# Moving the zero fills of a dispatch buffer to the head of the router stage, and three weight loads ahead of a store

### What does this kernel compute?

```python
x = x + L0_conv(_ln_c(x))                      # token mixer over 24x24 images, batch 8, 128 channels
t = x.reshape(8, 576, 128)
t = t + L0_ffn(_ln_t(t))                       # 8 experts, top 2, one shared expert   <- the change acts here
x = t.reshape(8, 24, 24, 128)
x = x + L1_conv(_ln_c(x))                      # self attention over 576 tokens of an image
t = x.reshape(8, 576, 128)
t = t + L1_ffn(_ln_t(t))                       # 16 experts, top 1, with a capacity    <- reads the dispatch rows

def L0_ffn(x, ...):                            # n = 4608 tokens, E = 8, H = 64
    shared = (silu(x @ shared_gate) * (x @ shared_up)) @ shared_down
    probs = softmax(x @ router)
    scores, idx = top_k(probs, 2)
    combine = zeros((n, E)).at[arange(n)[:, None], idx].set(scores)
    y = (silu(x @ W_gate[e]) * (x @ W_up[e])) @ W_down[e]       # for every e
    return shared + einsum("ne,end->nd", combine, y)

def L1_ffn(x, ...):                            # capacity = int(1.2 * n / 16)
    buf = zeros((16, capacity, 128)).at[route, pos].set(x)       # the dispatch rows
    y = buf @ expert_w.T + expert_b
    return where(keep, y[route, pos], x) * route_prob
```

### Which lines change?

The memset of the zero rows moves from the ninth pair unit to the start of the block, on GpSimd. All seven zero fills are issued at once when it is done, ahead of the first store of weights, and no longer between the spreads of the chunks 4 to 10. The spreads of the chunks 3 and 4 are issued ahead of the late store of weights (that of chunk 2 already was); the wait for that store's landing stays ahead of the spread of chunk 5.

```diff
--- before.py
+++ after.py
@@ -641,6 +641,9 @@
 
         def router_gpsimd():
             nc.gpsimd.memset(wd[H2:P, NB2 - 1, :], 0.0).then_inc(wz3, 1)
+            nc.gpsimd.wait_ge(wz3, 1)
+            nc.gpsimd.memset(zrow, 0.0).then_inc(z4, 1)
+            nc.gpsimd.wait_ge(z4, 1)
 
         def router_vector(dve):
             def apply(g):
@@ -827,9 +830,7 @@
                     if v >= 2:
                         pool.wait_ge(h_ok, pair_unit(v - 2) + 1)
                     nc.gpsimd.tensor_tensor(t4[v % 2], cB[c % 2][:, u % NB2, :], s4[u % 2], ALU.mult).then_inc(t_ok, 1)
-                    if v == 8:
-                        nc.gpsimd.memset(zrow, 0.0).then_inc(z4, 1)
-                    elif u in RSTD_AT:
+                    if u in RSTD_AT:
                         g = RSTD_AT.index(u)
                         pool.wait_ge(var5, g + 1)
                         norm_rstd(GT, g, P, rs5)
@@ -842,6 +843,10 @@
                 z.wait()
 
         def moe_sync(sp):
+                sp.wait_ge(z4, 1)
+                for k in range(ZFILLS):
+                    sp.dma_start(slots[k * P * 12:(k + 1) * P * 12, :].rearrange("(p t) c -> p t c", t=12),
+                                 zrow).then_inc(zf4, 16)
                 store_weights(sp, 0, 1, cs[0])
                 sp.wait_ge(cs[0], 16)
                 spread(sp, 0, 0, cin0)
@@ -849,14 +854,12 @@
                 store_weights(sp, 1, EARLY, cs[1])
                 sp.wait_ge(cs[1], 16)
                 spread(sp, 1)
-                sp.wait_ge(t_ok, NB2 - 1)
-                spread(sp, 2)
+                for c in (2, 3, 4):
+                    sp.wait_ge(t_ok, (NB2 - 1) * (c - 1))
+                    spread(sp, c)
                 store_weights(sp, EARLY, NT // TB, cs[2])
-                sp.wait_ge(t_ok, 2 * (NB2 - 1))
-                spread(sp, 3)
                 sp.wait_ge(cs[2], 16)
-                sp.wait_ge(z4, 1)
-                for c in range(4, CHUNKS):
+                for c in range(5, CHUNKS):
                     sp.wait_ge(t_ok, (NB2 - 1) * (c - 1))
                     spread(sp, c)
                     if c in (CHUNKS - 3, CHUNKS - 2):
@@ -864,13 +867,6 @@
                         sp.wait_ge(k0, QK_FILLS)
                         sp.wait_ge(sth, 2 * (n + 1))
                         rows_to(sp, n)
-                    for k in range(4 * (c - 4), min(4 * (c - 3), SLOTS // (SR * 12))):
-                        sp.dma_start(slots[k * SR * 12:(k + 1) * SR * 12, :].rearrange("(p t) c -> p t c", t=12),
-                                     zrow[:SR]).then_inc(zf4, 16)
-                    if c - 8 in range(NT // 12):
-                        first = SLOTS + (c - 8) * P * 12
-                        sp.dma_start(slots[first:first + P * 12, :].rearrange("(p t) c -> p t c", t=12),
-                                     zrow).then_inc(zf4, 16)
                 sp.wait_ge(zf4, 16 * ZFILLS)
                 for done in early_sems:
                     sp.sem_clear(done)
```

### Where does the old version spend its time?

One profiled execution on the slowest core, in us unless ns is written; L12 is line 12 of the kernel. 1 busy time (PEld: TensorE's weight loads), 2 busy tenths in 40 slices (PEclk: granted clock), 3 DMA queues, 4 the chain that ended last, 5 costly groups with the idle time before them and its releaser, 6 DMA issues.

```text
span 418.8 us, 6347 instructions
## 1 busy us (share of the span) xinstructions
PE 354.8 (85%) x2077; PEld 303.1 (72%) x2077; DVE 276.2 (66%) x901; ACT 151.5 (36%) x327; POOL 171.6 (41%) x188
## 2 busy tenths in 40 slices
PE   5975685999997999999969999997898873999870
PEld 5965684988875888888759999997898641983430
DVE  5836894875323665766574868675756686369997
ACT  2221162445341334432444555763654610430000
POOL 4760042003556775673305550101064763007773
PEclk9999555558996999999986999999999788899996
DMA  9940240006249445483010111110010113951335
GB/s 175 265 152 26 44 189 0 3 26 155 52 91 353 125 116 144 111 256 77 1 30 1 37 35 38 38 37 0 2 40 19 38 44 99 336 202 44 109 88 157
DMA packets 29502, 39.29 MB, mean 94 GB/s; under 512 B 4544, under 2 KB 24833, under 8 KB 29206
## 3 DMA queue, kind: packets, MB, share of 16 engines
q1 hardware_dynamic: 24958, 32.05, 28.5%
q0 software_dynamic: 1728, 3.54, 2.7%
q10 hardware_dynamic: 2784, 3.29, 2.3%
HBM read 22.92 MB, written 12.93 MB: 86 GB/s over the span
## 4 chain that ended last, share of the span: by engine, by line
PE 52%; POOL 10%; DVE 8%; issue 5%; ACT 5%; DMA 4%; POOLq 0%; SPq 0%; ACTq 0%; DVEq 0%
PE ps L905 8%; PE ps L1900 7%; POOL xn L1314 4%; PE ps L881 4%; PE ps L882 4%; PE ps L883 4%; PE ps L725 3%; PE ps L2048 3%; PE ps L1868 2%; PE ps L1880 2%; POOL wide L1314 2%; POOL slots L1282 2%; PE ps L735 2%; DMA wide<-combine_w 1%; PE ps L714 1%
## 5 line engine op out<-in xcount | busy, mean ns | idle before, releaser
L829 POOL TENSOR_TENSOR xe_all<-wide,wstage 128x384 f32<-128x384 f32 x48 | 48.2, 1007 | 71.9 <-ACT wstage L989 54.3
L1032 DVE TENSOR_TENSOR xe_all<-ps,xe_all 128x384 f32<-128x384 f32 x48 | 26.7, 556 | 45.9 <-POOL xe_all L829 43.4
L159 POOL TENSOR_TENSOR rstd<-sm,neg_half 128x9 f32<-128x9 f32 x10 | 18.0, 1805 | 90.7 <-DVE sm L153 72.5
L989 ACT ACTIVATE wstage<-ps 128x384 f32<-128x384 f32 (+1 forms) x60 | 29.3, 489 | 71.2 <-PE ps L883 66.9
L1900 PE MATMUL ps<-V,wide 128*128 128x129 f32 x400 | 52.0, 279 | 0.0
L881 PE MATMUL ps<-wide,gu_w 128*128 128x384 f32 x108 | 48.2, 446 | 3.9 <-DVE xe_all L1032 3.9
L905 PE MATMUL ps<-xe_all,wd 128*128 128x384 f32 x120 | 49.6, 497 | 0.0
L1900 PEld LDWEIGHTS ps<-V,wide 128*128 128x128 f32 x400 | 49.1, 194 | 0.1
L1944 PE MATMUL ps<-ew,xTd 128*128 128x512 f32 x72 | 37.5, 658 | 3.6 <-DVE R L1611 3.5
L1611 DVE SCALAR_TENSOR_TENSOR R<-ps,dense_w,R 128x128 f32<-128x128 f32 x144 | 38.3, 342 | 1.3 <-PE ps L1944 1.1
L882 PE MATMUL ps<-wide,gu_w 128*128 128x384 f32 x108 | 37.5, 347 | 0.0
(11 more groups left out here) (268 smaller groups left out, 778.4 us busy)
## 6 DMA issues: line engine op xcount, KB each, us to landing
wide<-combine_w SPq DMA_DIRECT2D x22, 384.0 KB, 5.5
slots<-xe_all SPq DMA_DIRECT2D x7, 768.0 KB, 7.8
xe_all<-slots SPq DMA_DIRECT2D x16, 192.0 KB, 3.9
slots<-wide ACTq DMA_DIRECT2D x16, 192.0 KB, 2.8
xall<-in_x SPq DMA_DIRECT2D x8, 288.0 KB, 6.5
out<-R SPq DMA_DIRECT2D x9, 192.0 KB, 2.3
Q<-sQK SPq DMA_DIRECT2D x8, 144.0 KB, 2.4
K<-sQK SPq DMA_DIRECT2D x8, 144.0 KB, 2.5
```

The costliest lines, as they stand in the source:

```text
L829: nc.gpsimd.tensor_tensor(t4[v % 2], cB[c % 2][:, u % NB2, :], s4[u % 2], ALU.mult).then_inc(t_ok, 1)
L989: nc.scalar.activation(s4[u % 2][:r], bank[u % 2][:r, :CH], ACT.Silu).then_inc(s_ok, 1)
L1032: nc.vector.tensor_tensor(h4[u % 3], bank[2 + pair(u) % 2][:, :CH], t4[pair(u) % 2], ALU.mult).then_inc(h_ok, 1)
```

### How long did it take before?

| | before |
|---|---|
| median of 3 runs | 419.14 us (418.85 to 423.84) |
| profiled execution, span | 418.8 us |
| TensorE matmul busy | 354.8 us (85%) |
| VectorE, GpSimd, ScalarE busy | 276.2, 171.6, 151.5 us |
| share of the chain that ended last | PE 52%, POOL 10%, DVE 8%, issue 5%, ACT 5%, DMA 4% |
| zero fills | 7 transfers of 768.0 KB, median 7.8 us from issue to landing |
| spreads | 22 halves of 384.0 KB, median 5.5 us; the memset of the zeros takes 1.39 us |

### Did it help?

The edit saved 1.1% of the run time.

| | before | with the change |
|---|---|---|
| median | 421.49 us (418.85 to 424.36, 4 runs) | 414.72 us (413.18 to 417.66, 4 runs) |
| profiled execution, span | 418.8 us | 415.9 us |
| TensorE matmul busy | 354.8 us | 355.0 us |

The ratio is 0.989, 95% interval 0.985 to 0.994: about 4.5 us less. Over all experiments 11 executions of the changed kernel average 415.5 us and 55 of the kernel before 420.8 us (one more, at 550.35 us, is left out), 5.3 us apart.

The account below looks back on a forecast made before the run. TensorE was taken to bound the mixture stage, except for one hole. 419.1 us less 3.0 us of waiting and 3.0 us of half clock gave 413.1 us, 413.4 us with a little given back later; range 410.3 to 417.0 us.

Parts of the forecast that it names:

- clock term: Mixture stage, 128.5 to 135 us: TensorE's clock stays up instead of falling to half level, gain 3.0 us.
- the sum: Whole kernel: 419.1 us less 3.0 and 3.0 us gives 413.1 us, with a little given back 413.4 us.
- The wait: Mixture stage: TensorE's gate matmuls no longer stand until 128.50 us for chunk 3's spread, gain 3.0 us.
- Nearly all of that moves the later stages forward: Behind the mixture's hole: TensorE is full, so nearly all of the 3.0 and 3.0 us reaches later stages.
- The fills: Sync queue after 67.62 us: seven fills, 5.5 MB at 335 GB/s, run from about 69.5 to 86 us.
- the slower case: Fills at some 160 GB/s end near 104 us, hold first store and spreads some 14 us: 427 us; no chance given.
- The late store: Sync queue in the mixture: now behind chunk 4's spread, it leaves only about a microsecond later.
- Removing the fills later frees transfers that TensorE did not wait for: Later fills, at their old place: removing them frees transfers TensorE did not wait for; no gain counted.
- the mixed stretch: 125 to 135 us, mostly fills: moved on average 335 GB/s, the rate taken for the seven fills.

### Why was the prediction right in its mechanism and wrong in the size of the clock term?

The main cause of the gain: in the kernel before, the load of chunk 3's routing weights stood in the in-order queue behind a store that could not leave before 119.94 us. TensorE stood 3.0 to 3.5 us for it and then ran at 1.2 GHz for some 3 us, in one profile for 6. With the load issued ahead of the store both are gone: attention's first long wait ends at 209.4 us on average over three profiles (209.69, 209.15, 209.47) against 215.0 us (215.61, 214.51, 214.99) before, a gain of 5.6 us. Of it 3.4 to 3.8 us are the wait, and 1.5 us, in the first profile 2.7, the half clock. The time went from 421.49 to 414.72 us, ratio 0.989 (0.985 to 0.994); over all runs, 420.8 to 415.5 us on average.

- Forecast was 413.4 us within 410.3 to 417.0. The measured 414.72 us lies inside. The forecast gain of 5.7 us, 1.4%, compares with 1.1% from the paired runs (0.6 to 1.6%) and with 5.3 us over all executions. That the kernel became faster is clear of the noise, as the sum had said.
- The wait: 3.0 us forecast. It vanished, and with only the fills moved it stayed at 3.02 us, so the order of the loads is its cause. It was worth a little more than forecast: 3.4 us in the profiles where TensorE stood 3.0 us, 3.8 us in two others of the kernel before, where it stood 3.4 and 3.5 us.
- The clock: 3.0 us forecast, and this is the step that failed, a term taken at twice its usual size. It was read off one execution, in which the clock stayed at its half level for 6 us. In five further profiles with the same hole it did so for some 3 us. Measured from the end of the wait to the same later matmuls, TensorE needs 4.22 us when the hole is kept but filled with 18 added matmuls, whose results nobody reads, and the clock stays at 1.00; it needs 6.96 us in the execution that the forecast used and 5.68 to 5.76 us in the five others. So the fall costs 1.5 us, and 2.7 us in that one. The same experiment shows the cause: with the clock kept up under the same load of transfers the kernel took 0.995 (0.991 to 0.999) of the time before, about 2.1 us less. The Trainium skill, page "TensorE: Matmul & The Clock Gate", section "What's actually happening", says of the slow matmuls at a kernel's start that their number differs between runs of one kernel, with the state in which the start meets the clock gate. The profiles show the same kind of spread for a fall in the middle of the kernel, behind the hole: 0.77 and 0.55 in one execution and 0.93 and 0.73 in another.
- That the sum was still near is in part luck: the clock term was 1.5 us too large in five of six profiles, the wait 0.4 to 0.8 us too small, and 419.1 us, from three executions, was a low start for a kernel that averages 420.8 us over 55.
- "Nearly all of that moves the later stages forward": right on average, not in every execution. In the first profile of the change 3 us are lost again near 285 us, to half clock behind two waits of about 1.2 us. A later execution of the same kernel has no such loss (span 411.7 us), and a kernel that still has the hole lost 2.9 us at the same place in one execution and nothing in the next. It is not a price of the change. The forecast compared one profile with three times and allowed 0.3 us for all this, where executions of one kernel differ by 5 to 8 us.
- The fills: forecast to end at about 86 us with nobody waiting. Right: they were issued from 69.46 us on, moved 400 GB/s, ended near 84 us, and the store at 89.81 us left on time. The 160 GB/s of the slower case did not come. Its consequence was forced by seven more fills: the loads left 7 us late, and the kernel took 1.011 (1.005 to 1.018) of the time before, where the slower case had 14 us of delay and 427 us. The Trainium skill, page "DMA: Bandwidth & Descriptors", section "Queues, rings and completion order", says that each engine takes the descriptors of one issuing queue in order; this run agrees: the first loads, which wait for the landing of a store behind the fills, left at 98.31 us instead of 91.28.
- The late store was forecast to leave about a microsecond later. It left at 122.16 us instead of 119.94, 2.2 us later, and nothing was lost by it: GpSimd waited for no load in the mixture of the changed kernel.
- "Removing the fills later frees transfers that TensorE did not wait for": right for the old order, wrong for the new one. With the loads moved and the fills left, chunk 5's load stood behind four fills, GpSimd waited 3.45 us, attention came 1.8 us later than with the whole change, and the ratio was 0.992. Moving the fills is worth nothing alone (1.003, 0.998 to 1.007) and about 1.8 us at attention's wait once the loads are moved.

### What carries over to other kernels?

In an in-order queue look for the transfer that waits for something late and for what stands behind it; move the ready loads ahead of it, and then look at what the next load will stand behind. A wait of TensorE costs its length and the half clock after it; price the second part from several executions, not from one profile: behind one and the same wait it cost 1.5 us in five executions and 2.7 us in a sixth. Where a wait of 2 to 3 us can't be removed, matmuls into a free bank, whose results nobody reads, kept the clock up: 17 of them at the head of attention took the changed kernel from 0.989 to 0.980 of the time before.

### What did the runs show that was not expected?

- Standing 1.1 to 1.2 us twice within 5 us halved the clock in some executions (0.68 from 285 to 290 us) and not in others (1.00), in the same kernel; two pieces of 1.08 and 0.76 us in the mixture left it at 1.00 in the one profile that has them, and one wait of 3.0 to 3.5 us lowered it in all six profiles that have it, by different amounts.
- Half clock in the whole router stage (0.50 from 70 to 90 us) cost nothing up to the first store: it left 22.0 us after GpSimd's memset at the head of the block in an execution of the kernel before at half clock (67.62 to 89.63 us) and in one at full clock (67.41 to 89.40 us).
- Fills of 6 KB per partition row wrote 400 GB/s to DRAM from 70 to 80 us, when no other large transfer ran, more than the 335 GB/s taken from the mixed stretch.
